# Second attention: ScalarE writes the near mask of the exponentials into PSUM, and each pair's masks change order

## The chip, the cores and the metric

The kernel runs on one core of a Trainium2 chip. The metric is the device time of one execution in microseconds; lower is better. Engines are named as in the profile: PE is TensorE, ACT is ScalarE, DVE is VectorE, POOL is GpSimd, SP is SyncE.

## The reference, cut to what matters

A model of four layers runs over 32 batches of 256 tokens with 128 features: a first attention ("a"), a mixture of experts ("f"), a second attention ("b"), and the mixture of experts again ("g"). Each layer adds its result to x.

```python
x = x + attn_a(layernorm(x))      # 16 heads of 8, causal
x = x + ffn(layernorm(x))         # 8 experts, top 2
x = x + attn_b(layernorm(x))      # 16 heads of 8, sliding window of 128
x = x + ffn(layernorm(x))

# attn_b, per batch and head
rel = arange(S)[:, None] - arange(S)[None, :]
scores = q @ k.T * scale + where((rel >= 0) & (rel < 128), 0.0, -1e30)
y = softmax(scores) @ v
```

## The kernel before, in words

The four stages run one after the other. In both attentions the batches are a software pipeline: `step(b, k, free)` is written once for each engine, and at step b the engines work on batches b-5 to b+4. The order of the work on every engine is written out by hand, and engines meet only at semaphores.

A batch has 16 heads in four groups. A step holds four **pair rounds** on PE (`pair_round(b, u, k)`, u = 0 to 3). One round fills two PSUM tiles of three banks (128x512 each): `ps_scores[1]` takes scores from which the row maxima are found (`maxima`, for a batch that comes one or two steps later), and `ps_scores[0]` takes the transposed scores of batch b from which the exponentials are taken (`scores`). Banks 1 and 2 hold the "wide" half (keys of the first 128 tokens against all queries), bank 0 the "near" half (the second 128 keys, for which only the second 128 queries count).

Each tile gets its mask first, and the score matmuls are added on top. A mask is itself a matmul: the identity times a bf16 mask that is repeated over the columns (`mask_wide`, L1388 in the second attention and L1392 in the first; `mask_near`, L1379). The near mask's matmul covers all 512 columns of bank 0. In the second attention the wide masks cover all columns of banks 1 and 2, in the first only half of them. Before: the maxima's wide masks (after a wait for `a.max`, the DVE's reading of the tile's last content), the exponentials' wide masks (after `a.exp`, ACT's reading), the exponentials' near mask, and the maxima's near mask (after `bank_0_read`, since bank 0 of that tile is lent to other rounds between the pairs). Then 16 matmuls of the scores follow (L1424 to L1436), in turn for both tiles.

After the pair, DVE takes the row maxima (`near_max` L1000, `wide_max` L1005, in this order; behind pair 3 `normalise` lies between the two) and ACT takes the exponentials (`exp`, L667). PE meanwhile does the smaller rounds that stand between the pairs: u = 0 is followed by `oT_round`, `pv_round(b-1, 3)` and `stack_round(b+2, 1)`; u = 1 by `y_round`, `xrT_round`, `pv_round(b, 0)` and `qk_round`; u = 2 by `xnT_round`, `v_round`, `logits_round`, `counts_round`, `negmax_round` and `pv_round(b, 1)`; u = 3 by `heads_round`, `pv_round(b, 2)` and `stack_round(b+3, 0)`.

ACT's step, in its order: `copy_oT`, exp 0, `copy_stacks(b+2, 1)` (two copies, L689 and L691, that wait for the stack round), `copy_pv` L698, exp 1, `copy_y`, `copy_xrT`, `copy_qk`, `copy_xnT`, exp 2, `copy_v`, `copy_negmaxT` L702, `copy_lc`, `route_exp`, exp 3, `copy_stacks(b+3, 0)`. SP's queue waits for `copy_negmaxT` and then issues four DMAs (L445) that put the maxima into the rows of `qk_stack`; the first pair of the batch waits for them (`a.negmax_rows`).

Of the kernel before, what the change touches and what calls it, by code (L numbers as in the profile page):

```python
# [31 lines left out]
P = 128  # L32
# [3 lines left out]
HG = 4  # L36
G = H // HG
# [65 lines left out]
class Attention:  # L103


    def __init__(self, m, tag):
        self.window = tag == "b"
        self.weights = m.sem(f"{tag}_weights")
        self.xn = m.sem(f"{tag}_xn")
        self.xnT_ps = m.sem(f"{tag}_xnT_ps")  # L110
        self.xnT = m.sem(f"{tag}_xnT")
        self.qk_ps = m.sem(f"{tag}_qk_ps")
        self.qk = m.sem(f"{tag}_qk")
        self.qk_split = m.sem(f"{tag}_qk_split")
        self.v_ps = m.sem(f"{tag}_v_ps")
        self.v = m.sem(f"{tag}_v")
        self.stack_ps = m.sem(f"{tag}_stack_ps")
        self.stack = m.sem(f"{tag}_stack")
        self.max_ps = m.sem(f"{tag}_max_ps")
        self.max = m.sem(f"{tag}_max")  # L120
        self.negmax = m.sem(f"{tag}_negmax")

        self.negmaxT_ps = m.sem(f"{tag}_negmaxT_ps")
        self.negmaxT = m.sem(f"{tag}_negmaxT")
        self.negmax_rows = m.sem(f"{tag}_negmax_rows")
        self.scores_ps = m.sem(f"{tag}_scores_ps")
        self.exp = m.sem(f"{tag}_exp")
        self.probs_used = m.sem(f"{tag}_probs_used")
        self.pv = m.sem(f"{tag}_pv")
        self.heads_ps = m.sem(f"{tag}_heads_ps")  # L130
        self.o = m.sem(f"{tag}_o")
        self.oT_ps = m.sem(f"{tag}_oT_ps")
        self.oT = m.sem(f"{tag}_oT")
        self.y_ps = m.sem(f"{tag}_y_ps")
        self.y = m.sem(f"{tag}_y")
        self.x = m.sem(f"{tag}_x")
        self.stats = m.sem(f"{tag}_stats")
        self.neg_step = m.sem(f"{tag}_neg_step")
# [43 lines left out]
def build(nc, ins, out, stages=("a", "f", "b", "g")):  # L182
    with ExitStack() as ctx:
# [9 lines left out]
        def live(b):  # L193

            return type(b) is not int or 0 <= b < NB

        def later(b):

            return type(b) is not int or b > 0
# [413 lines left out]
        def _(act):  # L613
# [40 lines left out]
            def attention(t):  # L654
# [7 lines left out]
                def exp(b, u):  # L662

                    act.wait_ge(a.probs_used, 4 * b + u + 1)
                    act.wait_ge(a.scores_ps, 4 * b + u + 1)
                    scores = ps_scores[0][:].rearrange("p a b -> p (a b)")
                    nc.scalar.activation(probs[:, u % 2, :], scores, ACT.Exp).then_inc(a.exp, 1)  # L667

                def copy_xnT(n, k):
                    act.wait_ge(a.xnT_ps, n + 1)  # L670
                    nc.scalar.copy(xnT[:, k, :], ps_work[:, 0, :]).then_inc(a.xnT, 1)
# [10 lines left out]
                def copy_v(n, par):  # L682
                    act.wait_ge(a.v_ps, n + 1)
                    nc.scalar.copy(v[:, par, :, :, 0:HD],
                                   ps_work[:, 0, :].rearrange("p (a s e) -> p a s e", s=G, e=HD)).then_inc(a.v, 1)

                def copy_stacks(n, i, k):
                    act.wait_ge(a.stack_ps, 2 * n + i + 1)
                    nc.scalar.activation(qk_stack[:, k, :, 2 * i + 1, :], ps_k, ACT.Identity,  # L689
                                         bias=ones_rows[:, 0:1]).then_inc(a.stack, 1)  # L690
                    nc.scalar.activation(qk_stack[:, k, :, 2 * i, :], ps_work[:], ACT.Identity,  # L691
                                         bias=ones_rows[:, 0:1]).then_inc(a.stack, 1)
# [7 lines left out]
                def copy_negmaxT(n):  # L700
                    act.wait_ge(a.negmaxT_ps, n + 1)
                    nc.scalar.copy(negmaxT[:], ps_negmaxT).then_inc(a.negmaxT, 1)  # L702
# [22 lines left out]
                def copy_xrT(r):  # L725
                    act.wait_ge(e.xnT_ps, r + 1)
                    nc.scalar.copy(xrT[:], ps_xrT[:, 0:S]).then_inc(e.xnT, 1)
# [6 lines left out]
                def step(b, k):  # L734


                    if live(b - 2):
                        copy_oT(b - 2)
                    if live(b):
                        exp(b, 0)  # L740
                    if live(b + 2):
                        copy_stacks(b + 2, 1, (k + 2) % SPAN)

                    if live(b - 1):
                        copy_pv(b - 1)
                    if live(b):
                        exp(b, 1)
                    if live(b - 2):
                        copy_y(b - 2)
                    if e and live(b - 3):  # L750
                        copy_xrT(b - 3)
                    if live(b + 3):
                        copy_qk(b + 3)

                    if live(b + 4):
                        copy_xnT(b + 4, k)
                    if live(b):
                        exp(b, 2)
                    if live(b + 1):
                        copy_v(b + 1, (k + 1) % 2)  # L760
                        copy_negmaxT(b + 1)
                    if e and (live(b - 3) or live(b - 4)):
                        copy_lc(b)

                    if e and live(b - 3):
                        route_exp(b - 3)
                    if live(b):
                        exp(b, 3)
                    if live(b + 3):
                        copy_stacks(b + 3, 0, (k + 3) % SPAN)  # L770

# [427 lines left out]
        def _(pe):  # L1199
# [59 lines left out]
            def attention(t):  # L1259
# [136 lines left out]
                def pair_round(b, u, k):  # L1396


                    n, r, kn = (b + 1, u ^ 2, (k + 1) % SPAN) if u < 2 else (b + 2, u ^ 2, (k + 2) % SPAN)
                    maxima, scores = ps_scores[1], ps_scores[0]  # L1400
                    if live(n):
                        if r == 0:
                            pe.wait_ge(a.stack, 4 * n + 4)
                        if r or later(n):
                            pe.wait_ge(a.max, 8 * n + 2 * r)
                        mask_wide(maxima, causal[:], window, 1)
                    if live(b):
                        if u == 0:
                            pe.wait_ge(a.negmax_rows, 16 * HG * (b + 1))
                        if u or later(b):  # L1410
                            pe.wait_ge(a.exp, 4 * b + u)
                        mask_wide(scores, window_kq[:, 0, :], window_kq, 0)
                        mask_near(scores, window_kq[:, 0, :])
                    if live(n):
                        bank_0_read(b, u)
                        mask_near(maxima, causal[:])

                    def strip(g, rows):
                        return slice(g * ROWS, g * ROWS + rows)
                    for j in range(G):  # L1420
                        wide, near = (1 + j // 2, slice((j % 2) * S, (j % 2) * S + S)), slice(j * P, (j + 1) * P)
                        if live(n):
                            at = strip(r, SPLIT)
                            to_max = mm(maxima[:, wide[0], wide[1]], q_stack[at, kn, j, P:S], k_stack[at, kn, j, :],  # L1424
                                        start=False, stop=True, skip_group_check=True)
                        if live(b):
                            at = strip(u, SPLIT + NEG_MAX_ROWS)
                            to_exp = mm(scores[:, wide[0], wide[1]], k_stack[at, k, j, 0:P], q_stack[at, k, j, :],  # L1428
                                        start=False, stop=True, skip_group_check=True)
                        if live(n):  # L1430
                            at = strip(r ^ 1, SPLIT)
                            to_max = mm(maxima[:, 0, near], q_stack[at, kn, j, 0:P], k_stack[at, kn, j, 0:P],  # L1432
                                        start=False, stop=True, skip_group_check=True)
                        if live(b):
                            at = strip(u ^ 1, SPLIT + NEG_MAX_ROWS)
                            to_exp = mm(scores[:, 0, near], k_stack[at, k, j, P:S], q_stack[at, k, j, P:S],  # L1436
                                        start=False, stop=True, skip_group_check=True)
                    if live(n):
                        to_max.then_inc(a.max_ps, 1)
                    if live(b):  # L1440
                        to_exp.then_inc(a.scores_ps, 1)
# [167 lines left out]
```

## Time and profile before

| what | before |
|---|---|
| median of 3 runs | 2228.64 us (2225.17 to 2233.17) |
| the profiled execution's own time | 2218.69 us |
| its span | 2216.9 us |
| PE busy | 1871.3 us (84% of the span) |
| DVE busy | 1664.7 us (75%) |
| ACT busy | 1183.5 us (53%) |
| POOL busy | 819.1 us (37%) |
| chain that ended last | PE 33%, issue 23%, DVE 21%, POOL 16% |

The table gives shares over four unlike stages. The two attentions take the span from about 80 to 670 us and from about 1160 to 1750 us; what bounds them is read from their own stretches. A row of the timeline shows the start, the duration, the engine, the line, the tile written and the tiles read, and in brackets how long the engine had been idle before and what released it. Matmuls overlap in PE's pipeline, so their durations don't add; the distances of their starts do.

### The profile page before, as it was taken

What the parts mean: (1) busy time and instruction counts of PE and PEld (TensorE: products, weight loads), DVE (VectorE), ACT (ScalarE), POOL (GpSimd) and SP (SyncE); (2) the same over time, 40 slices, a digit from 0 to 9 for tenths busy, and PEclk for the clock granted to TensorE, in tenths of its full rate; (3) what the DMA queues carried; (4) which work ended last, traced back from release to release, by engine and by line L of the source; (5) the groups of instructions that cost most, each with busy time, mean ns of one, the idle gap of its engine ahead of it and who ended that gap; (6) DMA issues with size and microseconds to landing.
All of it is one profiled execution on the core that took longest, in us unless ns stands there. A gap on an engine that the chain in (4) does not pass through costs nothing.

```text
span 2216.9 us, 53910 instructions
## 1 busy us (share of the span) xinstructions
PE 1871.3 (84%) x18888; PEld 1400.3 (63%) x18888; DVE 1664.7 (75%) x4757; ACT 1183.5 (53%) x2094; POOL 819.1 (37%) x863
## 2 busy tenths in 40 slices
PE   2899999999982999999269999999999739999990
PEld 1555555555552999999135555555555439999990
DVE  4578888888866777777646788888888667777772
ACT  1466666566651666666126655656665426666650
POOL 0002223222234666666500122222222436666565
PEclk9899999999995999999659999999999869999995
DMA  3000000000003677677500000000000047677758
GB/s 106 3 3 16 16 18 18 16 17 18 18 23 115 224 229 234 226 233 234 162 1 4 8 18 18 16 15 17 18 18 18 22 141 233 225 235 228 231 199 232
DMA packets 127732, 212.07 MB, mean 96 GB/s; under 512 B 16456, under 2 KB 97994, under 8 KB 127178
## 3 DMA queue, kind: packets, MB, share of 16 engines
q1 hardware_dynamic: 109898, 172.74, 24.5%
q0 software_dynamic: 17408, 35.95, 4.8%
q8 instruction: 112, 1.84, 0.4%
q10 hardware_dynamic: 256, 1.07, 0.2%
q14 instruction: 58, 0.48, 0.1%
HBM read 167.49 MB, written 42.24 MB: 95 GB/s over the span
## 4 chain that ended last, share of the span: by engine, by line
PE 33%; issue 23%; DVE 21%; POOL 16%; DMA 3%; ACT 2%; SPq 1%; POOLq 0%; DVEq 0%; ACTq 0%
POOL y_by_token L591 11%; DVE negmax L1005 8%; PE ps_scores L1388 6%; PE ps_scores L1379 5%; DVE negmax L1000 5%; PE ps_scores L1424 4%; POOL probs L586 4%; PE ps_scores L1392 3%; PE ps_scores L1432 3%; PE ps_o L1457 3%; PE ps_scores L1480 1%; PE ps_work L1351 1%; PE ps_work L1318 1%; DMA w<-y_by_token 1%; PE ps_work L1325 1%
## 5 line engine op out<-in xcount | busy, mean ns | idle before, releaser
L667 ACT ACTIVATE probs<-ps_scores 128x1536 f32<-128x1536 f32 x256 | 372.1, 1453 | 91.3 <-PE ps_scores L1436 91.3
L591 POOL DMA_INDIRECT y_by_token<-probs,y_row x288 | 339.0, 1177 | 164.7 <-POOL probs L586 117.2
L631 ACT ACTIVATE gelu<-ps_scores,w 128x256 f32<-128x256 f32 x576 | 241.6, 470 | 245.7 <-PE ps_scores L1225 245.7
L884 DVE SCALAR_TENSOR_TENSOR probs<-ps_scores,w,gelu 128x256 f32<-128x256 f32 x576 | 252.3, 480 | 154.0 <-ACT gelu L631 154.0
L1223 PE MATMUL ps_scores<-moe_hi 128*128 128x256 f32 x1152 | 351.2, 305 | 4.0 <-DVE moe_lo L907 4.0
L548 POOL DMA_INDIRECT x_by_slot<-rows,slot_now x256 | 251.1, 981 | 252.5 <-DVE rows L1144 184.8
L1000 DVE TENSOR_REDUCE negmax<-ps_scores 128x4 f32<-128x512 f32 x256 | 176.7, 690 | 205.8 <-PE ps_scores L1432 204.1
L1225 PE MATMUL ps_scores<-moe_hi,moe_lo 128*128 128x256 f32 x1152 | 327.0, 284 | 0.0
L1224 PE MATMUL ps_scores<-moe_lo,moe_hi 128*128 128x256 f32 x1152 | 326.8, 284 | 0.0
L1005 DVE TENSOR_REDUCE negmax<-ps_scores 128x4 f32<-128x1024 f32 x256 | 311.0, 1215 | 0.0
L1234 PE MATMUL ps_scores<-w,probs 128*128 128x128 f32 x2304 | 304.5, 275 | 2.0 <-DVE probs L884 2.0
L1234 PEld LDWEIGHTS ps_scores<-w,probs 128*128 128x128 f32 x2304 | 282.9, 192 | 2.4 <-DVE probs L884 2.4
L561 POOL TENSOR_TENSOR x<-x,y_att 128x256 f32<-128x256 f32 x64 | 46.2, 722 | 597.5 <-ACT y_att L722 597.4
L1223 PEld LDWEIGHTS ps_scores<-moe_hi 128*128 128x128 f32 x1152 | 221.1, 192 | 4.8 <-DVE moe_lo L907 4.8
L1224 PEld LDWEIGHTS ps_scores<-moe_lo,moe_hi 128*128 128x128 f32 x1152 | 221.7, 192 | 0.0
L1225 PEld LDWEIGHTS ps_scores<-moe_hi,moe_lo 128*128 128x128 f32 x1152 | 220.7, 192 | 0.0
L1424 PEld LDWEIGHTS ps_scores<-qk_stack 24*128 24x128 f32 x1024 | 141.2, 191 | 109.5 <-issue 109.5
L902 DVE TENSOR_TENSOR moe_lo<-w,moe_hi 128x1024 fp32r<-128x1024 f32 x144 | 176.6, 1226 | 28.9 <-ACT moe_hi L620 20.9
L1424 PE MATMUL ps_scores<-qk_stack 24*128 24x256 f32 x1024 | 194.5, 310 | 0.0
L1428 PE MATMUL ps_scores<-qk_stack 26*128 26x256 f32 x1024 | 190.9, 306 | 0.0
L1432 PE MATMUL ps_scores<-qk_stack 24*128 24x128 f32 x1024 | 174.6, 291 | 0.0
L1436 PE MATMUL ps_scores<-qk_stack 26*128 26x128 f32 x1024 | 171.2, 287 | 0.0
(213 smaller groups left out, 4425.7 us busy)
## 6 DMA issues: line engine op xcount, KB each, us to landing
w<-in_experts SPq DMA_DIRECT2D x144, 836.0 KB, 4.3
x_slots<-x_by_slot SPq DMA_DIRECT2D x144, 130.0 KB, 4.4
w<-y_by_token SPq DMA_DIRECT2D x64, 256.0 KB, 4.0
y_by_token<-probs,y_row POOLq DMA_INDIRECT x288, 3.4
qk_stack<-negmaxT SPq DMA_DIRECT2D x256, 8.0 KB
x_by_slot<-rows,slot_now POOLq DMA_INDIRECT x256, 2.4
out<-x SPq DMA_DIRECT2D x4, 1024.0 KB, 9.2
x_by_slot<-in_no_rows ACTq DMA_DIRECT2D x8, 130.0 KB, 3.8
```

Source lines behind the costliest of these rows:

```text
L548: pool.indirect_dma_start(out=x_by_slot, in_=rows[:, par, j, c, :], in_offset=None, out_offset=bass.IndirectOffsetOnAxis(ap=slot_now[:, pa ...
L591: pool.indirect_dma_start(out=y_by_token, in_=y[:, par, s_, :], in_offset=None, out_offset=bass.IndirectOffsetOnAxis(ap=y_row[:, par, s_:s ...
L631: last = nc.scalar.activation(gelu[:, c, :], ps_gate(c), ACT.Gelu, bias=w[:, par, B_GATE + c:B_GATE + c + 1])
L667: nc.scalar.activation(probs[:, u % 2, :], scores, ACT.Exp).then_inc(a.exp, 1)
L884: last = nc.vector.scalar_tensor_tensor(hid[:, par % 2, c, :], ps_up(c), w[:, par, B_UP + c:B_UP + c + 1], gelu[:, c, :], ALU.add, ALU.mult)
L1000: nc.vector.tensor_reduce(negmax[:, 0, u ^ 1, :], ps[:, 0, :].rearrange("p (j k) -> p j k", j=G), AX.X, ALU.max, negate=True).then_inc(a.m ...
L1005: nc.vector.tensor_reduce(negmax[:, 1, u, :], pairs, AX.X, ALU.max, negate=True).then_inc(a.max, 1)
L1223: mm(out_c, w_hi[:, par % 2, cols], hi, start=True, stop=False)
L1224: mm(out_c, w_hi[:, par % 2, cols], lo, start=False, stop=False)
L1225: last = mm(out_c, w_lo[:, par % 2, cols], hi, start=False, stop=True)
L1234: last = mm(ps_y[par % 2][:, s_, :], hid[:, par % 2, c, s_ * P:(s_ + 1) * P], w[:, par, W_DOWN + c * D:W_DOWN + (c + 1) * D], start=(c == ...
L1424: to_max = mm(maxima[:, wide[0], wide[1]], q_stack[at, kn, j, P:S], k_stack[at, kn, j, :], start=False, stop=True, skip_group_check=True)
```

## The change

Of the second attention alone: a new function `near(b, u)` on ACT copies the bf16 near mask, repeated four times, from SBUF into bank 0 of `ps_scores[0]`, once exponential u-1 has read the tile (a wait for ACT's own `a.exp`). It stands at four places of ACT's step: near 1 after `copy_stacks(b+2, 1)`, near 2 after `copy_xrT` and ahead of `copy_qk`, near 3 after `copy_v` and ahead of `copy_negmaxT`, and the next batch's near 0 straight behind exp 3. PE waits for it (`a.near`) in place of its own mask matmul, in every pair but the very first.

Of both attentions: in `pair_round` the masks of the exponentials come ahead of all masks of the maxima. PE waits for `a.exp` first, and in the second attention for `a.near`, before it comes to the wait for `a.max`.

```diff
+                def near(b, u):
+                    if u == G:
+                        b, u = b + 1, 0
+                    if a.window and live(b):
+                        act.wait_ge(a.exp, 4 * b + u)
+                        nc.scalar.copy(ps_scores[0][:, 0, :].rearrange("p (j c) -> p j c", j=G),
+                                       window_kq[:, 0, :].unsqueeze(1).to_broadcast([P, G, P])).then_inc(a.near, 1)
...
                     if live(b + 2):
                         copy_stacks(b + 2, 1, (k + 2) % SPAN)
+                    if live(b):
+                        near(b, 1)
...
                     if live(b + 1):
                         copy_v(b + 1, (k + 1) % 2)
+                    if live(b):
+                        near(b, 3)
+                    if live(b + 1):
                         copy_negmaxT(b + 1)
...
                     if live(b):
                         exp(b, 3)
+                        near(b, G)
...
+                    if live(b):
+                        if u == 0:
+                            pe.wait_ge(a.negmax_rows, 16 * HG * (b + 1))
+                        if u or later(b):
+                            pe.wait_ge(a.exp, 4 * b + u)
+                        mask_wide(scores, window_kq[:, 0, :], window_kq, 0)
+                        if a.window and 4 * b + u:
+                            pe.wait_ge(a.near, 4 * b + u)
+                        else:
+                            mask_near(scores, window_kq[:, 0, :])
                     if live(n):
                         if r == 0:
                             pe.wait_ge(a.stack, 4 * n + 4)
                         if r or later(n):
                             pe.wait_ge(a.max, 8 * n + 2 * r)
                         mask_wide(maxima, causal[:], window, 1)
-                    if live(b):
-                        if u == 0:
-                            pe.wait_ge(a.negmax_rows, 16 * HG * (b + 1))
-                        if u or later(b):
-                            pe.wait_ge(a.exp, 4 * b + u)
-                        mask_wide(scores, window_kq[:, 0, :], window_kq, 0)
-                        mask_near(scores, window_kq[:, 0, :])
-                    if live(n):
                         bank_0_read(b, u)
                         mask_near(maxima, causal[:])
```

## Rows read from the trace of the kernel before

**Rows 1.** Busy time by stretch: bounds and length, engines' busy us (instructions), granted clock.

```profile
1194.00:1655.00 461.00, 428.64 (x4790) 248.07 (x4786) 378.82 (x1149) 276.75 (x453) 116.50 (x132) 1.00 0.05 15
166.00:618.00 452.00, 410.01 (x4843) 253.90 (x4836) 389.18 (x1201) 278.78 (x457) 128.38 (x144) 0.96 0.06 18
```

**Rows 2.** Timeline of PE, one step of the second attention: pairs 0, 1, and the logits.

```profile
1401.57 0.61 PE L1388 MATMUL ps_scores<-window,ident_bf 128*128 128x512 bf16 x2 [0.39 <-DVE negmax L1005]
...
1402.66 0.38 PE L1379 MATMUL ps_scores<-causal,ident_bf 128*128 128x512 bf16 x1
...
1402.97 0.39 PE L1424 MATMUL ps_scores<-qk_stack 24*128 24x256 f32 x1
...
1405.71 0.61 PE L1388 MATMUL ps_scores<-window,ident_bf 128*128 128x512 bf16 x2 [0.18 <-DVE negmax L1005]
...
1407.11 0.38 PE L1424 MATMUL ps_scores<-qk_stack 24*128 24x256 f32 x1
...
1414.37 0.61 PE L1480 MATMUL ps_scores<-router,xrT 128*128 128x8 f32 x4
```

**Rows 3.** Timeline of ACT, the same step.

```profile
1399.06 1.45 ACT L667 ACTIVATE probs<-ps_scores 128x1536 f32<-128x1536 f32 x1 [0.41 <-PE ps_scores L1436]
1401.22 0.69 ACT L689 ACTIVATE qk_stack<-ps_scores,ones_rows 128x512 fp32r<-128x512 f32 x1 [0.71 <-PE ps_scores L1340]
...
1404.38 1.46 ACT L667 ACTIVATE probs<-ps_scores 128x1536 f32<-128x1536 f32 x1
1405.73 0.69 ACT L689 ACTIVATE qk_stack<-ps_scores,ones_rows 128x512 fp32r<-128x512 f32 x1
1406.30 0.70 ACT L691 ACTIVATE qk_stack<-ps_work,ones_rows 128x512 fp32r<-128x512 f32 x1
1406.87 0.61 ACT L698 COPY pv<-ps_o 128x512 f32<-128x512 f32 x1
...
1410.97 0.47 ACT L678 ACTIVATE qk<-ps_work,bq 128x256 f32<-128x256 f32 x1 [0.99 <-PE ps_work L1319]
```

**Rows 4.** Timeline of DVE, the same step.

```profile
1413.63 0.69 DVE L1000 TENSOR_REDUCE negmax<-ps_scores 128x4 f32<-128x512 f32 x1
```

**Rows 5.** ACT's groups of instructions: count, busy us, mean ns, idle before them.

```profile
L698 ACT COPY pv<-ps_o 128x512 f32<-128x512 f32 x64 | 38.6, 604 | 0.9 <-PE ps_o L1460 0.9
```

**Rows 6.** SP's DMA issues of one step: ns min/median/max, first and last start.

```profile
L445 SPq DMA_DIRECT2D qk_stack<-negmaxT x4: 610/611/620, 1396.5 to 1398.5; - x4
```

**Rows 7.** Timeline of PE, first attention: masks of pair 0 and of pair 1.

```profile
406.95 0.39 PE L1392 MATMUL ps_scores<-causal,ident_bf 128*128 128x256 bf16 x2 [0.39 <-DVE negmax L1005]
...
407.61 0.38 PE L1379 MATMUL ps_scores<-causal,ident_bf 128*128 128x512 bf16 x1
...
411.42 0.39 PE L1379 MATMUL ps_scores<-causal,ident_bf 128*128 128x512 bf16 x1
```

**Rows 8.** Timeline of ACT, first attention.

```profile
399.68 1.46 ACT L667 ACTIVATE probs<-ps_scores 128x1536 f32<-128x1536 f32 x1
...
404.44 1.45 ACT L667 ACTIVATE probs<-ps_scores 128x1536 f32<-128x1536 f32 x1
406.59 0.69 ACT L689 ACTIVATE qk_stack<-ps_scores,ones_rows 128x512 fp32r<-128x512 f32 x1 [0.70 <-PE ps_scores L1340]
...
409.33 1.46 ACT L667 ACTIVATE probs<-ps_scores 128x1536 f32<-128x1536 f32 x1
...
417.78 1.46 ACT L667 ACTIVATE probs<-ps_scores 128x1536 f32<-128x1536 f32 x1
...
424.19 1.45 ACT L667 ACTIVATE probs<-ps_scores 128x1536 f32<-128x1536 f32 x1 [1.50 <-PE ps_scores L1436]
```

**Rows 9.** PE's busy us and granted clock around a fall, and in the second attention.

```profile
415.40:419.40 4.00, 3.02 (x31) 1.00 0.02 6
419.40:422.80 3.40, 3.40 (x31) 0.50 0.01 2
...
1412.00:1416.00 4.00, 3.54 (x50) 1.00 0.00 0
```

More of the change, by code:

```diff
@@ L127, in __init__ @@
         self.exp = m.sem(f"{tag}_exp")
+        self.near = m.sem(f"{tag}_near") if self.window else None
         self.probs_used = m.sem(f"{tag}_probs_used")
@@ L751, in step @@
                         copy_xrT(b - 3)
+                    if live(b):
+                        near(b, 2)
                     if live(b + 3):
@@ L1400, in pair_round @@
                     maxima, scores = ps_scores[1], ps_scores[0]
+                    if live(b):
+                        if u == 0:
[7 more added lines that the diff above has]
+                            mask_near(scores, window_kq[:, 0, :])
                     if live(n):
```

## The prediction

> **What bounds the kernel now.** I read the busy time by stretch first, since the change touches only the attentions. In the second attention PE is busy for 429 of 461 us and DVE for 379, while ACT has 184 us to spare [rows 1]; the two attentions differ in one column, the granted clock: 1.00 throughout the second, 0.96 over the first [rows 1]. Busy shares don't tell what moves the end, so the timelines of one step come next. On PE, pairs 0 and 1 of the second attention start their masks when DVE's wide maximum releases them, after 0.39 and 0.18 us of idle [rows 2]; pairs 2 and 3 start straight behind PE's own work. On ACT, exponential 0 is followed at once by the two stack copies and `copy_pv`, without a gap [rows 3]. So the loop goes round PE, DVE and ACT, each pair has a last release of its own, and the change must be priced pair by pair. All distances below are within one step, and there are 32 steps in each attention.
>
> **The second attention without the clock.** Six masks of 512 columns go at (1402.66 - 1401.57) / 5 = 0.22 us each, and the first score matmul follows the start of the last by 0.31 us [rows 2]. That is what each removed mask matmul is worth, where PE is what the pair waits for.
>
> The new ACT write has no row before. Its bounds: 0.43 us if only columns count (the exponential's 1.45 us for 1536 columns less the 0.60 us of the 512-column copy, over 1024 columns, times 512), and 0.70 us, the dearest copy of 512 columns [rows 3, 5]. I take 0.60, the copy L698 of the same width [rows 5]. The Trainium skill (ScalarE: Activation LUTs, Step-by-step: what each stage is for) notes that ScalarE writes faster into PSUM than into SBUF, which speaks for the lower part; by the lower bound the stall below would be 0.17 us shorter per step, and its sign stays.
>
> *Pair 0.* PE is free at 1401.57 - 0.39 = 1401.18 [rows 2]. Exponential 3 of the batch before ended at 1400.51, near 0 follows it and ends at about 1401.1, in the idle time ahead of the stack copy at 1401.22 [rows 3]. So PE can put the two wide masks of the exponentials into what was its wait, 1401.18 to 1401.62, then the maxima's two, and the maxima's near mask at 1402.05, just after the stack copy that lends the bank is done (1401.91) [rows 3]. The matmuls start at 1402.36 and not at 1402.97: -0.61 us. What could spoil it: PE now asks for the four DMAs of the maxima's rows at 1401.18 and not at 1402.0, and near 3 pushes `copy_negmaxT`, SP's wait and these DMAs back by up to half a us. Their last issue ends at 1399.1 [rows 6], 2.1 us before; no row shows the landing, but it was there by 1402.0. If it landed only then, pair 0 would lose about 0.5 us instead. I take the gain, because 1.6 us are left.
>
> *Pair 1.* This is the place where it goes wrong. The exponential starts 1.41 us after pair 0's first matmul, the stack copies 2.76 and 3.33 after it, and the next place in ACT's queue is 3.90 after it, where `copy_pv` stands today [rows 2, 3]. Near 1 is queued there, behind both copies. With 0.60 us it ends at +4.50, and PE, which now waits for it ahead of all three masks of the maxima, starts them at about +4.56 and the matmuls at 4.56 + 0.44 + 0.31 = +5.31. Before it was 1407.11 - 1402.97 = +4.14 [rows 2]. That is +1.17 us (+1.0 to +1.27 by the bounds). DVE, which had been the last releaser here, is done 1.1 us earlier than ACT. Queued behind PE's wait are these three masks, all 16 matmuls, and with them both DVE's maxima and exponential 1. `copy_pv` moves back by the near write's time, and finishes while PE waits or multiplies.
>
> *Pairs 2 and 3.* Near 2 goes ahead of `copy_qk`, into ACT's 0.99 us of idle there [rows 3]; near 3 follows `copy_v`, ahead of copies that are done long before exponential 3, and PE has its rounds up to `pv_round(b, 1)` to do meanwhile. Both pairs lose one mask, 0.22 us each. But between them the logits round starts at 1414.37, 0.05 us after DVE's near maximum (1413.63 + 0.69 = 1414.32) [rows 2, 4]; DVE is late here, so pair 2's gain ends in that wait and only pair 3's counts: -0.22 us.
>
> Sum for a step: -0.61 + 1.17 - 0.22 = +0.34 us, times 32 = +11 us. Bounds: with the short write and both masks counted about -0.05 a step (-2 us), with the dear write and pair 3's mask hidden too +0.66 (+21 us).
>
> **The first attention without the clock.** Only the order changes. Pair 0: PE is free at 406.56; the exponentials' masks take 0.44 us, the maxima's wide ones end at 407.22, but the near mask waits for the stack copy until 406.59 + 0.69 + 0.06 = 407.34, against 407.61 today: -0.27 us [rows 7, 8]. Pair 1: exponential 0 ends at 409.33 + 1.46 = 410.79, the four shorter masks ahead of the last take 0.66 us, and that last one starts at 411.51 and not at 411.42: +0.09 us [rows 7, 8]. Pairs 2 and 3 wait for neither. -0.18 us times 32 = -6 us. Both attentions together: +5 us.
>
> **The clock.** In the first attention PE falls to half its clock (1.2 of 2.4 GHz) again and again: over 452 us the mean is 0.96 [rows 1], so 452 x 0.04 / 0.5 = 36 us at half, some eleven falls like the one of rows 9 (3.4 us) in the 24 steps there. One fall makes the interval from exponential 2 to 3 6.41 us instead of 4.76 (424.19 - 417.78 against 404.44 - 399.68) [rows 8]: 1.65 us. In the 4 us before that fall PE had been busy for 3.02 us at full clock [rows 9]. The same place in the second attention has 3.54 us in 4 [rows 9], and no fall comes in 461 us. The change makes a weaker place there: in the 4 us from 0.7 us after pair 0's first matmul, PE is busy until +2.56 (1.86 us, up to the 0.18 us of idle) [rows 2], with the two masks of the exponentials (0.61 us), then waits for near 1 and starts the maxima's masks at +4.56 (0.14 us): 2.6 of 4 us, below what stood ahead of the fall. So I expect falls in the second attention too, between half the steps, as in the first, and nearly all. I take 20. The price is between 0.95 and 1.65 us: a fall here covers pair 1, the y and qk rounds and pair 2's first masks, but of its 3.4 us about 1.45 is exponential 1, which PE's clock does not stretch [rows 3]; (3.4 - 1.45) / 3.4 x 1.65 = 0.95. With 1.25: 20 x 1.25 = +25 us.
>
> The Trainium skill (TensorE: Matmul & The Clock Gate, HAM oscillation) says that a matmul loop which pauses in each round is throttled again in each round. That is the second rival below; the falls of rows 9 agree in kind, though in the first attention they come in about every second step only.
>
> **Sum.** 2218.7 us of the profiled execution + 5 + 25 = 2249 us. That execution lies 10 us under the median of the runs, so against the median the forecast is 2228.6 + 30 = 2258 us.
>
> **The rivals.** *No falls* (0.15): PE's wait at pair 1 is as computed but the clock stays at full, as it does now through the second attention's waits of 0.4 us. Then +5 us: 2234 us, at the edge of no change. Against it: 2.6 us is less than any stretch of rows 9.
> *A fall in nearly every step at full price* (0.13): 30 x 1.65 = 50, +5: 2284 us. For it: the weak place is long and comes in every step; against it the exponential inside.
> *Faster* (0.10): the first attention's falls go. Its steps get shorter by 0.18 us and PE's idle ahead of pair 0 is filled; the falls come in some steps and not in others, so a small shift may decide. Without all of them, about 14 in 32 steps at 1.65 us, it gains 23 us, and if the second attention has none either the time is 2228.6 + 5 - 23 = 2211 us. It decides if the place before the fall gets busier; against it, that place lies between pairs 2 and 3, where the new order changes nothing, so the falls should stay.
> The forecast, falls in about two thirds of the second attention's steps, has the remaining 0.62.
>
> **Range and chances.** A difference of 0.3% (6.7 us) is about what a measurement of this kernel can tell from none. The forecast and the second rival lie above it. Of the first rival I count 0.12 within it and 0.03 above, of the third 0.08 below it and 0.02 within: faster 0.08, same 0.14, slower 0.78. The likeliest case alone gives 2243 (half the steps, low price) to 2275. The range takes in the first rival and the second and leaves out the third: 2229 to 2286.
>
> **What would show it.** In the changed profile: in the second attention the 0.39 us of idle ahead of pair 0's masks are gone; pair 1's matmuls come 5.3 us after pair 0's, with PE waiting over a us for ACT's near write, itself straight behind the stack copies; the granted clock of the second attention is under 1.00, around 0.93. It is wrong if the clock there stays at 1.00, if the new wait is under 0.6 us, or if the first attention's mean clock rises.

## The result, and the profile after

The changed kernel takes 2260.5 us (2257.6 to 2263.4) against 2230.8 us before, measured side by side: a ratio of 1.0145, 95% interval 1.0123 to 1.0166. That is slower, by 27 to 37 us; the forecast was 30 us, 2258. The profiled execution took 2261.9 us, 43 us more than the one of before; that one lay 10 us under its own median, so the difference of the two profiles is larger than that of the medians.

The busy time by stretch of the changed kernel, first and second attention, columns as in [rows 1]:

```profile
160.00:620.00 460.00, 422.89 (x4955) 259.85 (x4947) 395.95 (x1221) 284.70 (x465) 128.38 (x144) 0.96 0.06 17
1200.00:1670.00 470.00, 418.13 (x4494) 238.01 (x4494) 365.54 (x1104) 311.88 (x527) 111.21 (x126) 0.94 0.05 15
```

The second attention, which ran at 1.00 [rows 1], now has a mean granted clock of 0.94. The first keeps its 0.96.

Its timeline of PE around pairs 0 and 1, in a step at full clock, answers to [rows 2]:

```profile
1541.52 0.61 PE L1406 MATMUL ps_scores<-window_kq,ident_bf 128*128 128x512 bf16 x2
1542.08 0.59 PE L1406 MATMUL ps_scores<-window,ident_bf 128*128 128x512 bf16 x2
1542.51 0.38 PE L1397 MATMUL ps_scores<-causal,ident_bf 128*128 128x512 bf16 x1
...
1545.74 0.61 PE L1406 MATMUL ps_scores<-window_kq,ident_bf 128*128 128x512 bf16 x2 [0.36 <-ACT probs L668]
1547.38 0.61 PE L1406 MATMUL ps_scores<-window,ident_bf 128*128 128x512 bf16 x2 [1.04 <-ACT ps_scores L676]
1547.83 0.38 PE L1397 MATMUL ps_scores<-causal,ident_bf 128*128 128x512 bf16 x1
...
1548.13 0.38 PE L1444 MATMUL ps_scores<-qk_stack 24*128 24x256 f32 x1
```

In pair 0 the bracket of [rows 2], 0.39 us of idle, is gone. In pair 1 PE waits twice: 0.36 us for exponential 0, and 1.04 us for the near write of ACT. ACT's timeline of the same step answers to [rows 3]:

```profile
1544.23 1.46 ACT L668 ACTIVATE probs<-ps_scores 128x1536 f32<-128x1536 f32 x1
1545.57 0.69 ACT L699 ACTIVATE qk_stack<-ps_scores,ones_rows 128x512 fp32r<-128x512 f32 x1
1546.14 0.70 ACT L701 ACTIVATE qk_stack<-ps_work,ones_rows 128x512 fp32r<-128x512 f32 x1
1546.71 0.62 ACT L676 CAST ps_scores<-window_kq 128x512 f32<-128x512 bf16 x1
1547.23 0.61 ACT L708 COPY pv<-ps_o 128x512 f32<-128x512 f32 x1
1549.02 1.45 ACT L668 ACTIVATE probs<-ps_scores 128x1536 f32<-128x1536 f32 x1 [1.18 <-PE ps_scores L1456]
```

ACT is never idle from 1544.23 to the near write's end at 1547.33, and PE goes on 0.05 us later. From exponential 0 to exponential 1 it is 4.79 us, in [rows 3] it was 3.61 (the next exponential there starts at 1407.99).

The clock in the changed kernel: PE's busy us and the granted clock ahead of a fall behind pair 1 and in it:

```profile
1401.97:1406.00 4.03, 2.63 (x29) 1.00 0.06 19
1406.00:1409.40 3.40, 3.40 (x31) 0.53 0.00 0
```

and around a fall between pairs 2 and 3, with all engines (PE, PEld, DVE, ACT, POOL):

```profile
1511.20:1515.20 4.00, 3.38 (x37) 2.12 (x34) 3.51 (x15) 2.72 (x6) 0.72 (x1) 1.00 0.00 0
1515.20:1518.60 3.40, 3.40 (x23) 1.19 (x21) 2.47 (x10) 1.02 (x4) 0.32 (x1) 0.53 0.02 7
```

The first has the 2.6 us of 4 that the forecast worked out. The second is a place the forecast did not expect: it lies between pairs 2 and 3, as in the first attention [rows 9], and before the change no fall came there in the second attention until its last steps.

### The profile page after: what moved, and what is told of

It is laid out like the page before. It is cut to its first block, busy times and chain, and to the rows that moved or that the text cites. A ratio compares the mean times of both kernels' runs of the same rounds, so it can differ in the third digit from the quotient of the medians.

```text
span 2260.1 us, 53874 instructions
## 1 busy us (share of the span) xinstructions
PE 1889.5 (84%) x18761; PEld 1402.5 (62%) x18761; DVE 1667.6 (74%) x4757; ACT 1249.7 (55%) x2221; POOL 818.4 (36%) x863
## 4 chain that ended last, share of the span: by engine, by line
PE 31%; issue 23%; POOL 16%; DVE 15%; ACT 8%; DMA 4%; SPq 2%; POOLq 0%; DVEq 0%; ACTq 0%
POOL y_by_token L592 10%; ACT probs L668 5%; PE ps_scores L1406 4%; POOL probs L587 4%; PE ps_scores L1444 4%; PE ps_scores L1397 3%; PE ps_scores L1410 3%; DVE negmax L1018 3%; PE ps_o L1477 3%; PE ps_scores L1452 2%; DVE negmax L1023 2%; PE ps_work L1358 2%; DMA qk_stack<-negmaxT 2%; SPq L446 1%; DMA w<-y_by_token 1%
## 5 line engine op out<-in xcount | busy, mean ns | idle before, releaser
L1444 PE MATMUL ps_scores<-qk_stack 24*128 24x256 f32 x1024 | 199.6, 316 | 0.0
L1448 PE MATMUL ps_scores<-qk_stack 26*128 26x256 f32 x1024 | 197.1, 313 | 0.1
L1477 PE MATMUL ps_o<-probs,v 128*32 128x256 f32 x2048 | 179.4, 425 | 0.1
L1452 PE MATMUL ps_scores<-qk_stack 24*128 24x128 f32 x1024 | 179.3, 297 | 0.0
```

What stands on the lines that cost most here:

```text
L1477: mm(out_t[j * VW:(j + 1) * VW, :], v_of(0, u, j), pr[:, 512 + j * S:512 + (j + 1) * S], start=(u == 0), stop=False, skip_group_check=True)
```

## The experiments

The table gives each run's median and its ratio to the kernel before, run alongside. A step is the distance from one exponential 0 to the next in the trace, in the middle of the second attention and without a fall; the falls are counted in its steps 3 to 29 of 32 (all kernels have one more or two at its very end).

| run | median us | ratio (95% interval) | step, us | falls behind pair 1 | falls between pairs 2 and 3 |
|---|---|---|---|---|---|
| before | 2225 to 2231 | 1 | 19.25 | 0 | 0 |
| changed kernel | 2260.5 | 1.0145 (1.0123 to 1.0166) | 19.65 | 13 | 6 |
| order only | 2215.9 | 0.9943 (0.9919 to 0.9966) | 18.98 | 0 | 0 |
| near only | 2249.9 | 1.0085 (1.0052 to 1.0117) | 19.57 | 0 | 8 |
| fill the wait | 2256.6 | 1.0127 (1.0087 to 1.0166) | 19.65 | 0 | 12 |
| near first | 2235.2 | 1.0036 (1.0015 to 1.0057) | 18.81 | 0 | 13 |
| near 0 only | 2201.2 | 0.9882 (0.9847 to 0.9917) | 18.68 | 0 | 1 |
| near first, PE mask 2 | 2209.5 | 0.9920 (0.9894 to 0.9947) | 18.81 | 0 | 0 |
| near 2 only | 2232.9 | 1.0021 (1.0002 to 1.0040) | 19.26 | 0 | 5 |
| near 0, repeats | 2186.2 | 0.9813 (0.9782 to 0.9845) | 18.68 | 0 | 1 |
| fill, PE mask 2 | 2241.3 | 1.0064 (1.0044 to 1.0084) | 19.65 | 0 | 1 |

**The order alone**, without ACT's write:

```diff
-                    if a.window and live(b):          # near()
+                    if False:
...
-                        if a.window and 4 * b + u:    # pair_round()
+                        if False:
```

> The new order alone: PE writes the near mask of the exponentials in all pairs again. Theory (the stall behind near 1 and the falls of the clock that follow it make the change slow): the first attention keeps its 17.92 us a step, 0.18 less than before. In the second, pair 0 gains 0.39 (three masks instead of two in PE's idle time) and pair 1 loses 0.19 (five masks behind exponential 0), so a step takes 19.05 us and the granted clock there stays at 1.00. Together about -12 us: 2219. Rival (the order is the culprit, since PE now waits for ACT ahead of DVE): slower than before by 15 us or more.

It is faster than before, by 8 to 18 us: the step took 18.98 us (19.05 expected), the first attention's 17.92. The busy time of its second attention, with the clock in the third column from the end:

```profile
1245.00:1650.00 405.00, 380.90 (x4272) 221.39 (x4272) 343.89 (x1062) 246.84 (x406) 110.18 (x125) 1.00 0.05 17
```

So the new order is not what makes the change slow; it is worth a gain by itself. Its rival falls.

**ACT's write alone**, in the order of before: the maxima's wide masks ahead of the exponentials' again.

```diff
+                    if live(n):
+                        ...
+                        mask_wide(maxima, causal[:], window, 1)
                     if live(b):
                         ...
                         if a.window and 4 * b + u:
                             pe.wait_ge(a.near, 4 * b + u)
                     if live(n):
-                        ...
-                        mask_wide(maxima, causal[:], window, 1)
                         bank_0_read(b, u)
                         mask_near(maxima, causal[:])
```

> ACT writes the near mask, but the order of before stays: the maxima's wide masks first, then the exponentials', then the wait for ACT's write, then the maxima's near mask. Theory (near 1 is late because two stack copies stand ahead of it in ACT's queue): PE still waits for it in pair 1, but with only one mask behind the wait and not three, so pair 1 loses 0.73 us and not 1.17; pairs 0 and 3 gain 0.22 each: 19.5 us a step where the clock is full. PE is busier in that stretch (3.0 of 4 us, as ahead of the falls of the first attention), so falls in some steps: +9 to +35 us on before, 2239 to 2265. Rival (the order is the culprit): within 5 us of before or faster.

19.57 us a step against 19.5 expected: exponential 1 comes 4.36 us after exponential 0, 0.75 later than before. The 8 falls are all between pairs 2 and 3; none is at pair 1, where one mask and not three stands behind the wait. The two halves of the change don't add: order alone gains about 13 us, the write alone costs about 19, and both together cost 32: pair 1's stall is then 1.18 us and not 0.75, and 19 falls came and not 8.

**PE's wait in pair 1 filled**, with work that changes nothing:

```diff
                         mask_wide(scores, window_kq[:, 0, :], window_kq, 0)
+                        if a.window and u == 1:
+                            mask_wide(scores, window_kq[:, 0, :], window_kq, 0)
+                            mask_wide(scores, window_kq[:, 0, :], window_kq, 0)
```

> The changed kernel, with PE's wait of 1.04 us in pair 1 of the second attention filled: the two wide masks of the exponentials are written twice more (four matmuls of 0.22 us, the same content). Theory (idle PE in pair 1 brings the clock down there): the steps with a fall behind exponential 0, 20.46 us each in the first half of the second attention, become steps of 19.65 us, and no fall starts between pairs 0 and 2. The falls between pairs 2 and 3 (in every second step of the last third) may come earlier or more often: 2243 to 2262 in all, so the trace tells more than the time. Rival (the stall alone makes a step 20.46 us, and the clock falls for another reason): the intervals from exponential 0 to 2 keep their 11.3 us and the falls stay where they are, or the time grows by the four matmuls, 0.9 us a step.

The 13 falls behind pair 1 went, all of them: with four matmuls more on PE, the steps of 20.46 us that the changed kernel had there are gone. So idle PE had brought the clock down. But the time hardly moved, since falls came between pairs 2 and 3 instead, in every second step from step 6 on (12 for 6), at 1.6 us each. The clock over the same stretch:

```profile
1245.00:1650.00 405.00, 376.08 (x3961) 205.98 (x3965) 319.71 (x979) 268.80 (x454) 102.26 (x115) 0.96 0.05 16
```

**Near 1 straight behind exponential 0**, ahead of the two stack copies, otherwise the changed kernel:

```diff
                         exp(b, 0)
+                        near(b, 1)
                     if live(b + 2):
                         copy_stacks(b + 2, 1, (k + 2) % SPAN)
-                    if live(b):
-                        near(b, 1)
```

> The changed kernel, with near 1 straight behind exponential 0 and ahead of the two stack copies in ACT's queue. Theory (its place in the queue makes the stall): near 1 ends about 1.1 us earlier; then the maxima's near mask, which needs the first stack copy, comes last, and pair 1 starts 0.8 us earlier than in the changed kernel. A step takes 18.85 us at full clock, 0.4 less than before, and no fall starts behind exponential 0. Without other falls about 2211 us; with a fall between pairs 2 and 3 in every second step, as in the last third of the changed kernel's second attention, about 2236. Rival (an ACT write into that bank costs what it costs wherever it is queued): 2250 us or more.

The step is 18.81 us (18.85 expected) and exponential 1 comes 3.95 us after exponential 0: 0.84 us of the stall is the place in ACT's queue and nothing else. The falls behind pair 1 went, those between pairs 2 and 3 came in 13 steps, and the time stands at 2235 us, as the theory had it for falls of that kind. What brings these was the open question, and the next three runs ask it.

**The same, with pair 2's near mask back on PE.** `near` leaves out u = 2, and PE writes that mask:

```diff
-                    if a.window and live(b):
+                    if a.window and u != 2 and live(b):
...
-                        if a.window and 4 * b + u:
-                            pe.wait_ge(a.near, 4 * b + u)
+                        if a.window and u != 2 and 4 * b + u:
+                            pe.wait_ge(a.near, 4 * b + u - (4 * b + u + 1) // 4)
```

> The run with near 1 straight behind exponential 0, and pair 2's near mask back on PE. Theory (PE's mask in pair 2 fills time in which PE otherwise waits for DVE's near maximum ahead of the logits; without it PE is idle longer there and the clock falls): a step at full clock keeps its 18.81 us, though PE has a matmul of 0.22 us more, and the falls between pairs 2 and 3, 14 or so at 1.6 us, go: about 22 us less than that run, 2213. Rival (the falls there have to do with pair 1 or with the ACT write of near 0 or near 3): the falls stay, about 2235 or, with the matmul, 2240.

One matmul more a step, the step is unchanged at 18.81 us, all 13 falls go, and the time is 26 us less. The groups of PE show what the mask does: the router's matmuls with the idle time ahead of them, near first without the mask on PE:

```profile
L1499 PE MATMUL ps_scores<-router,xrT 128*128 128x8 f32 x80 | 12.2, 262 | 3.3 <-DVE negmax L1017 1.1
```

and with it:

```profile
L1499 PE MATMUL ps_scores<-router,xrT 128*128 128x8 f32 x84 | 12.8, 261 | 0.3 <-DVE negmax L1017 0.3
```

Over about 20 steps 3.3 us of waiting against 0.3: in both runs the logits start 0.06 us behind DVE's near maximum, so the mask's time had become a wait for DVE. This edit also takes ACT's write out of pair 2, so it does not part the two by itself; the run with repeated masks, below, adds PE's matmuls alone, in the first attention, and there too the falls go.

**The kernel before with ACT's write in pair 2 only:**

```diff
+                    if a.window and u == 2 and live(b):       # near()
...
+                        if a.window and u == 2 and 4 * b + u: # pair_round()
+                            pe.wait_ge(a.near, b + 1)
+                        else:
                             mask_near(scores, window_kq[:, 0, :])
```

> The kernel before, with the one change that ACT writes the near mask of pair 2 of the second attention (order as before, pairs 0, 1 and 3 on PE). Theory (the mask's 0.22 us become idle time ahead of the logits): a step at full clock gets no shorter than by 0.05 us, 19.2 us, and falls appear between pairs 2 and 3 in a third to half of the steps at 1.6 us each: +12 to +25 us. Rival (a matmul less on the busiest engine does no harm by itself; falls need the stall of pair 1): no falls, 0 to -7 us.

The step is 19.26 us, as before to 0.01: the removed matmul bought nothing. Five falls came where there had been none, fewer than expected (a third to half of the steps), and the kernel is slower by 0.5 to 9 us. The falls show the direction, the size was expected too large. The time by itself shows little: in this trace the first attention, which the edit leaves as it was, has 15 falls for the 11 of before. The clock of its second attention:

```profile
1245.00:1650.00 405.00, 374.22 (x4119) 214.38 (x4111) 333.87 (x1033) 250.27 (x416) 104.48 (x118) 0.98 0.05 16
```

**Near 0 only**, with pair 1's masks in the order of before:

```diff
-                    if a.window and live(b):
+                    if a.window and u == 0 and live(b):
...
+                    if u == 1 and live(n):
+                        ...
+                        mask_wide(maxima, causal[:], window, 1)
                     if live(b):
                         ...
-                        if a.window and 4 * b + u:
-                            pe.wait_ge(a.near, 4 * b + u)
+                        if a.window and u == 0 and 4 * b + u:
+                            pe.wait_ge(a.near, b)
                         ...
-                    if live(n):
+                    if not (u == 1) and live(n):
                         ...
```

> ACT writes the near mask for pair 0 only, where it is idle; in pairs 1, 2 and 3 of the second attention PE writes it again, and in pair 1 of both attentions the maxima's wide masks come first again, as before. Theory: what pair 0 gained stays (0.6 us a step in the second attention, 0.27 in the first), and nothing else changes, so steps of 18.65 and 17.83 us against 19.26 and 18.10 before; the granted clock of the second attention is 1.00 again. About -28 us: 2200. Rival (an ACT write into that tile costs the clock wherever it is): falls in the second attention, 2215 or more.

18.68 and 17.84 us a step, 2201 us, a gain of 1.2%. Where ACT is idle its write is free, and no fall comes of it until the last steps. The rival, that any such write costs the clock, falls.

**The same, with two matmuls more in the first attention:**

```diff
                             mask_near(scores, window_kq[:, 0, :])
+                        if not a.window and u == 2:
+                            mask_near(scores, window_kq[:, 0, :])
+                            mask_near(scores, window_kq[:, 0, :])
```

> The run with near 0 only, and in pair 2 of the first attention the exponentials' near mask is written three times instead of once (two matmuls of 0.22 us more a step, the same content). Theory (the first attention's falls come from idle PE between its pairs 2 and 3, where the logits wait for DVE): a step at full clock stays at 17.83 us, since DVE is later than PE there, and the falls of the first attention go: some 13 at 1.6 us, so about 21 us less than near 0 only, 2179. Rival (PE is the bound, every matmul costs its time): 0.44 us a step more, 14 us, and the falls stay: 2214.

2186 us, 15 us under the run without them (21 expected) and 1.9% under the kernel before: the fastest of the study. The first attention by stretch, near 0 only and then with the repeats:

```profile
160.00:600.00 440.00, 409.31 (x4786) 249.75 (x4787) 383.03 (x1181) 275.36 (x451) 123.79 (x139) 0.96 0.06 18
```

```profile
160.00:600.00 440.00, 416.84 (x5018) 257.56 (x5018) 397.02 (x1222) 284.84 (x469) 128.49 (x144) 1.00 0.06 18
```

PE's busy time rises, the steps stay at 17.84 us, the granted clock goes from 0.96 to 1.00, and one fall is left in the whole first attention, at its end.

**Both idle stretches of the changed kernel filled**, by the two edits already shown (the four repeated masks in pair 1, pair 2's near mask on PE):

> The changed kernel with both idle stretches filled: pair 1's wait for ACT by four repeated masks, and pair 2's near mask back on PE. The stall and every wait of the change stay. Theory (the change costs its stall, 0.39 us a step in the second attention, and all the rest is the clock): the second attention's steps are all 19.65 us long, its granted clock is 1.00 but for the last steps, and the time is that of the rival without falls: 30 x 0.39 - 32 x 0.18 = +6 us on before, 2234. Rival (the ACT writes or the wait cost more than the stall): falls or not, above 2245.

```profile
1245.00:1650.00 405.00, 378.16 (x4141) 212.63 (x4140) 332.02 (x1025) 267.93 (x451) 106.93 (x121) 1.00 0.05 16
```

The steps are 19.65 us, the clock 1.00, one fall is left ahead of the last steps. The kernel is 10 to 19 us slower than before, where 6 was expected and 32 is the changed kernel's: 18 of the 32 us are the clock, and 14 are left without it. The traces show where these lie. From the first exponential of an attention to its last, the second took 19.1 us more than before: 13.2 in steps 3 to 29 (10.5 for 27 stalls of 0.39 us, and 1.5 for the one fall, in a step that is 0.37 us longer than the others in every kernel) and 5.9 in the steps ahead of them and behind them, some 4 us beyond the stall. The first took 3.8 us less, where 6 was expected. Why the first and the last steps are so much longer was not tested.

## Why the prediction was right, and where it was not

**Pair 0.** -0.61 us forecast; from exponential 3 to the next exponential 0 it is 4.75 us and was 5.32: -0.57.

**Pair 1.** +1.17 us forecast; 4.79 for 3.61: +1.18. (DVE's maximum, 1.1 us ahead of ACT in the forecast, ended at 1545.49, 1.84 us ahead of the near write; [rows 2] give about 1.8 too. No sum used this figure.) The price of the write, taken from the copy of the same width [rows 5], was near:

```profile
L676 ACT CAST ps_scores<-window_kq 128x512 f32<-128x512 bf16 x93 | 56.9, 612 | 0.7
```

612 ns against 604. The Trainium skill (ScalarE: Activation LUTs, Step-by-step: what each stage is for) would have made a write into PSUM the faster one; this row doesn't show it, though the copy of [rows 5] also reads from another place. The measurement decides, and near first shows that the place in the queue sets the stall.

**Pairs 2 and 3.** -0.22 us together, forecast; 5.36 and 4.75 for 5.58 and 4.75: -0.22. Near 2 only confirms that pair 2's mask buys nothing. A step of the second attention is 0.39 us longer (0.34 forecast), one of the first 0.18 shorter (0.18 forecast).

**The clock** was the right mechanism, but its price was wrong and one of its places was missed. The forecast had 20 falls at 1.25 us, all behind pair 1: 25 us. There were 19 in steps 3 to 29, some 20 us: 13 behind pair 1, where a step takes 20.46 us for 19.65, 0.8 us each and so under the lower bound of 0.95, and 6 between pairs 2 and 3, 21.30 for 19.65, 1.65 us each as in [rows 8].

The step that failed is the sentence "pair 2's gain ends in that wait": it was costed at nothing, and the wait it made longer brought the clock down in every second step from 18 to 28. Near first, with and without PE's mask in pair 2, and near 2 only show it.

The price failed in a term that the forecast left out. These are the exponentials of a step with a fall behind pair 1, and the first of the next:

```profile
1402.11 1.46 ACT L668 ACTIVATE probs<-ps_scores 128x1536 f32<-128x1536 f32 x1
1407.26 1.45 ACT L668 ACTIVATE probs<-ps_scores 128x1536 f32<-128x1536 f32 x1 [1.53 <-PE ps_scores L1456]
1413.43 1.46 ACT L668 ACTIVATE probs<-ps_scores 128x1536 f32<-128x1536 f32 x1
1417.77 1.45 ACT L668 ACTIVATE probs<-ps_scores 128x1536 f32<-128x1536 f32 x1 [0.59 <-PE ps_scores L1456]
1422.55 1.46 ACT L668 ACTIVATE probs<-ps_scores 128x1536 f32<-128x1536 f32 x1
```

Up to exponential 2 it takes 11.32 us, at full clock 10.15: 1.17 us more, within the forecast's bounds. But from exponential 2 to 3 it takes 4.34 us and not 4.75, so 0.41 us come back. The logits start about 0.5 us behind DVE's near maximum in these steps, at full clock 0.06: they no longer wait for it, which may be why; no run tests that.

**The sum** came as near as it did, 30 us for 32, partly by luck. With both idle stretches filled, 14 us were left where the forecast without falls had 5, so the clock cost about 18 us and not 25. The 9 us more are a sum of small terms in that run's trace: some 4 in the first and last steps of the second attention, which the forecast took to be like all others, 2 in the first attention, 1.5 in the one fall and 1.6 in a step longer by 0.39 us and not 0.34. They nearly cancel the 7 us less of the clock. One bound was also added up wrongly: half the steps at the low price are 16 x 0.95 + 5 = 20 us, 2249, and not 2243.

**The first attention's falls** came in 13 of its steps for 11 before, and in these two profiles they took back 3 of the 6 us that the order gained. That need not come from the order: near only and near 2 only keep the first attention of before, and their traces have 15 falls there.

The rivals: a fall in every step came nearest to being true, in steps 5 to 14 of the second attention, where one followed behind pair 1 in each, though not at full price. It ended at step 15, which is 0.37 us longer in every kernel; whether that ended it was not tested. The faster one, that the first attention's falls go by a shift of order, did not come about; they went only when PE was given more to do.

## What to carry to other kernels

Before work moves from a busy engine to an idle one, find its place in the idle engine's queue: the write was free behind exponential 3, where ACT waited, and cost 1.2 us behind two copies, though ACT had 40% of its time to spare. Taking a matmul away gains only where PE is what ends the wait; where another engine is later, it makes PE idle, and here that brought the clock down and made steps longer. Read the granted clock of each stretch ahead of such a change; if it already falls somewhere, repeated work in that place may be worth more than removed work elsewhere.

## What the runs showed of the hardware that I had not expected

A kernel got faster by more matmuls on its busiest engine: two of 0.22 us in each step of the first attention left the step at 17.84 us, raised the granted clock from 0.96 to 1.00 and took 15 us off. A fall's price differed by its place: 0.8 us behind pair 1, where an exponential lies inside it and a later wait for DVE gets shorter, 1.65 between pairs 2 and 3, where PE's own rounds follow one another. And falls fall into step with the loop: with one in each step, seven steps in a row took 20.44 to 20.49 us.
